# Cross attention: half of the value evacuations of groups 1 to 3 on VectorE instead of ScalarE

### What is the reference?

```python
# cross attention: x is 1 x 256 x 512, the context 1 x 4096 x 512; 16 heads of 32
q = (x @ Wq + bq).reshape(1, B * N, H, hd)
kv = (cond @ Wkv + bkv).reshape(1, -1, 2, H, hd)
k, v = (kv[:, :, 0], kv[:, :, 1])
...
q = _fq_sym(q, axis=-1)
k = _fq_sym(k, axis=-1)
v = _fq_sym(v, axis=2)            # 8 bit, one scale for each column over all 4096 tokens
attn = jnp.einsum('bhqd,bhkd->bhqk', q, k)
attn = jax.nn.softmax(attn.astype(jnp.float32), axis=-1)
attn = _fq_unsigned(attn, axis=-1)
out = jnp.einsum('bhqk,bhkd->bhqd', attn, v)
...
# then a second attention (MLA) and a quantized gated FFN, which the change doesn't touch
```

### What was edited?

Of the eight value steps of groups 1 to 3, the odd ones (twelve in all) are evacuated by VectorE with one `tensor_scalar` of two per-partition scalars, in the same formula. VectorE does it after the bias of the exponential, which is the last work of its slot; in these slots it follows the reciprocal of the row sums, and the next slot's output store follows it. ScalarE skips these steps. The counts of the two semaphores that tell who evacuated a step are adapted.

```diff
+        def evacuated_by_dve(g, j):
+            return g > 0 and j % 2 == 1
+
+        def value_evacuated(g, j):
+
+            if evacuated_by_dve(g, j):
+                return vevd, STEPS // 2 * (g - 1) + j // 2 + 1
+            return vevac, (STEPS + STEPS // 2 * (g - 1) + j // 2 + 1 if g else value_count(g, j))
...
-                    read[bank] = (vevac, value_count(g, j))
+                    read[bank] = value_evacuated(g, j)
...
             def max_values(g, j):
-                n = value_count(g, j)
-                dve.wait_ge(vevac, n)
+                dve.wait_ge(*value_evacuated(g, j))
...
+            def evacuate_values(g, j, bank):
+                dve.wait_ge(vproj, value_count(g, j))
+                dve.wait_ge(vtr, NCH * (g - 1) + j // 2 + 1)
+                dve.tensor_scalar(v32[:, j * TOK:(j + 1) * TOK], ps[:, bank, :], unscale_v[:, j:j + 1],
+                                  bv_sb[:, g:g + 1], ALU.mult, ALU.add).then_inc(vevd, 1)
...
                 if late and s % 2 == 0:
                     out_scale((s - 2) // 2)
+                for g, j, bank in value_steps(s):
+                    if evacuated_by_dve(g, j):
+                        evacuate_values(g, j, bank)
...
                 if s:
                     for g, j, bank in steps:
-                        store_projected_values(g, j, bank)
+                        if not evacuated_by_dve(g, j):
+                            store_projected_values(g, j, bank)
```

More of the change, by code:

```diff
@@ L181, in build @@
         vscale = sem("v_scales")
-        vproj, vevac, vabs, vint, vtr, vsd, vsa = (sem(n) for n in (
-            "v_projected", "v_evacuated", "v_absmax", "v_rounded", "v_turned", "v_stored_by_dve", "v_stored_by_act"))
+        vproj, vevac, vevd, vabs, vint, vtr, vsd, vsa = (sem(n) for n in (
+            "v_projected", "v_evacuated_by_act", "v_evacuated_by_dve", "v_absmax", "v_rounded", "v_turned",
+            "v_stored_by_dve", "v_stored_by_act"))
         skt, sktE = sem("sk_turned"), sem("sk_evacuated")
```

### Where does the old version spend its time?

One profiled execution on the slowest core, in us unless ns is written; L12 is line 12 of the kernel. 1 busy time (PEld: TensorE's weight loads), 2 busy tenths in 40 slices (PEclk: granted clock), 3 DMA queues, 4 the chain that ended last, 5 costly groups with the idle time before them and its releaser, 6 DMA issues. The chain is left out here.

```text
span 582.8 us, 10649 instructions
## 1 busy us (share of the span) xinstructions
PE 531.9 (91%) x4283; PEld 333.8 (57%) x4286; DVE 457.6 (79%) x858; ACT 364.7 (63%) x431; POOL 28.4 (5%) x28
## 2 busy tenths in 40 slices
PE   3999999999899999999998788699999899996995
PEld 2444555543566656665665565488884565652582
DVE  2599999966899989998999797401593889878995
ACT  5624656464799889988998788400343753586342
POOL 0300000000300200030005100000000000000000
PEclk9999999999999999999998788899999999997999
DMA  8723300042345435553556459603938204300000
GB/s 319 264 74 87 130 1 1 0 142 85 119 148 182 165 107 176 166 168 112 160 177 241 170 165 432 265 1 95 319 163 341 106 0 180 111 0 0 2 2 36
DMA packets 20145, 78.84 MB, mean 135 GB/s; under 512 B 2176, under 2 KB 3200, under 8 KB 16896
## 3 DMA queue, kind: packets, MB, share of 16 engines
q1 hardware_dynamic: 20096, 78.16, 37.8%
HBM read 75.27 MB, written 0.79 MB: 131 GB/s over the span
## 5 line engine op out<-in xcount | busy, mean ns | idle before, releaser
L1122 DVE CUSTOM_DVE_ANT_0 arena<-ps,arena 128x1024 f32<-128x1024 f32 x128 | 152.5, 1220 | 16.2 <-issue 7.7
L1530 ACT ACTIVATE arena<-arena,small 128x4096 int16<-128x4096 f32 x32 | 121.5, 3798 | 2.5 <-DVE small L1135 2.4
L600 PE MATMUL ps<-arena 128*128 128x512 f16 x384 | 100.1, 380 | 0.0
L641 PE MATMUL ps<-small,arena 128*128 128x128 bf16 x1024 | 81.7, 225 | 8.1 <-DVE arena L1142 4.8
L566 PE MATMUL ps<-arena 128*128 128x512 f16 x384 | 85.2, 379 | 1.2 <-DVE arena L1053 1.2
L641 PEld LDWEIGHTS ps<-small,arena 128*128 128x128 bf16 x1024 | 61.1, 100 | 17.8 <-issue 6.9
L1537 ACT ACTIVATE arena<-ps 128x512 int32<-128x512 int32 x96 | 56.9, 593 | 21.7 <-PE ps L641 21.3
L815 PE MATMUL ps<-arena 128*128 128x256 f32 (+1 forms) x288 | 67.3, 397 | 0.7 <-ACT arena L1619 0.7
L815 PEld LDWEIGHTS ps<-arena 128*128 128x128 f32 x288 | 55.7, 194 | 11.8 <-issue 3.3
L566 PEld LDWEIGHTS ps<-arena 128*128 128x128 f16 x384 | 37.2, 98 | 43.6 <-issue 1.5
L657 PEld LDWEIGHTS ps<-arena 128*128 128x128 f16 x1024 | 43.0, 97 | 30.1 <-issue 8.2
(11 more groups left out here) (172 smaller groups left out, 729.5 us busy)
## 6 DMA issues: line engine op xcount, KB each, us to landing
arena<-key_scales SPq DMA_DIRECT2D x64, 512.0 KB, 5.0
arena<-in_ctxT SPq DMA_DIRECT2D x8, 1024.0 KB, 6.8
arena<-in_wg SPq DMA_DIRECT2D x4, 1024.0 KB, 7.2
arena<-in_wo SPq DMA_DIRECT2D x2, 2048.0 KB, 11.6
arena<-in_wu SPq DMA_DIRECT2D x4, 1024.0 KB, 6.9
arena<-in_wd SPq DMA_DIRECT2D x4, 1024.0 KB, 5.8
arena<-in_wuq SPq DMA_DIRECT2D x1, 3072.0 KB, 24.9
arena<-in_wkr SPq DMA_DIRECT2D x1, 2048.0 KB, 13.9
```

The costliest lines, as they stand in the source:

```text
L600: last = pe.matmul(ps[:, bank, :], wv16[wpart][:, k, g * P:(g + 1) * P], ctx16[cpart][:, k, tok], start=(k == 0 and i == 0), stop=(k == KC ...
L641: last = pe.transpose(ps[:, bank, :].bitcast(BF16)[:, b * P:(b + 1) * P], p16[u % 2][:, (8 * q + b) * P:(8 * q + b + 1) * P].bitcast(BF16) ...
L1122: dve.tensor_tensor_reduce(sc[:, u % 2, i * SCW:(i + 1) * SCW], ps[:, 2 * (n % 2):2 * (n % 2) + 2, :].rearrange("p a b -> p (a b)"), skb[: ...
L1530: act.activation(p16[u % 2], sc[:, u % 2, :], ACT.Exp, bias=ebias[:, u % 2:u % 2 + 1], scale=sq[:, i:i + 1], accum_out=rsum[:, u:u + 1]).t ...
```

### How long did it take before?

| what | before |
|---|---|
| time, median of 3 runs (range) | 581.57 us (580.71 to 582.5) |
| span of the profiled execution | 582.8 us |
| TensorE products busy | 531.9 us (91%) |
| VectorE busy | 457.6 us (79%) |
| ScalarE busy | 364.7 us (63%) |
| value evacuation of all groups (L1523, ScalarE) | 32 of 776 ns, 24.6 us |
| absolute maximum of the values (L1091, VectorE) | 32 of 677 ns, 21.5 us |

### What was expected?

It took TensorE, VectorE and ScalarE as nearly full, with VectorE gapless in the reciprocal slots. Twelve pairs at 0.4 us made 4.8 us, 3.6 us after absorption at group starts; forecast 585.2 us, between 582.4 and 588.0.

### Did it help?

The edit cost 0.8% of the run time.

The changed kernel takes 587.38 us, the kernel before 582.45 us in the same comparison: a ratio of 1.008, with a 95% interval of 1.006 to 1.0099. Timed again beside the experiments it took 587.0 us against 582.86 us (1.0064, 1.0039 to 1.0089). So the change costs 4 to 5 us.

The account below looks back on a forecast made before the run.

Parts of the forecast that it names:

- 3.6 us were forecast: Over the twelve pairs of slots: 4.8 us longer, of which 3.6 us remain after absorption at group starts.
- the wrong wait: In the pairs of slots: TensorE waiting for a free score bank because VectorE lags behind the scores.
- ScalarE's relief is worth nothing, since it would wait for the turned quarter: Behind ScalarE's twelve evacuations, 9.3 us: without them ScalarE only waits for TensorE's turn; the exponential starts no earlier.
- An evacuation costs VectorE 0.69 us, some 0.6 us in its stream, like a copy of that size: VectorE's twelve 128x512 PSUM reads: each about 0.69 us, some 0.6 us in a full stream, together 7 to 8 us.
- A pair of slots becomes 0.4 us longer: Reciprocal slot plus the other: 0.6 us added less about 0.2 us of gap; twelve pairs make 4.8 us.
- Because VectorE has no gap, lags behind the scores, and TensorE then waits for a free score bank: In slots with the reciprocal: how the evacuation on a gapless VectorE lengthens a pair by 0.4 us.
- The forecast score bank: In the lengthened pairs: the free bank of scores TensorE was to wait for, as VectorE lags; 0.4 us a pair.
- The slots at the start of a group absorb one evacuation in four: Where VectorE waits for TensorE anyway: a good part of one evacuation in four absorbed, 4.8 us becoming 3.6 us.
- The rival: Slots hang on ScalarE: half its 9.3 us returns, less VectorE's cost; about 579 us; faster by over 0.3% got 0.07.

### Why was the prediction right or wrong?

The main cause: each of the twelve evacuations puts 0.71 us into VectorE's order between the last score scaling of a slot and the first of the next, and TensorE, which has no gap in these slots, is stopped for about 0.3 us behind nine of them. In eight of the nine it stops at the one PSUM bank of the values, which it gets back later than from ScalarE: 0.75 us from the turn to the next value product instead of 0.45 us, and 2.7 us of waiting recorded over the 8 places. TensorE can't make this up, since its own work fills the slot: 6.46 us from scores to scores without an evacuation, 6.76 us with one. Where a group ends VectorE has hardly a gap either, and the whole 0.56 us by which the evacuation lengthens VectorE's slot is lost, part of it at the value bank and part at a bank of the scores (0.93 us of waiting instead of 0.68 us).

- The time, 585.2 us between 582.4 and 588.0, slower: right; 587.38 us was measured, 1.008 times before. In the slots in question the kernel lost 3.4 us where 3.6 us were forecast. That the sum came so near is in part luck: it followed the wrong wait, and, as told below, an instruction priced too low met a saving that it didn't count. The rest of the 4 to 5 us is not traced to a place; the interval of the second comparison (1.0039 to 1.0089) holds 3.4 us as well, that of the first (1.006 to 1.0099) begins just above it.
- "ScalarE's relief is worth nothing, since it would wait for the turned quarter": right. With ScalarE's twelve evacuations gone and nobody making them the kernel took 582.91 us against 582.86 us of the kernel before, and ScalarE waited 0.70 us for TensorE's turn in their place.
- "An evacuation costs VectorE 0.69 us, some 0.6 us in its stream, like a copy of that size": too low. It takes 0.79 us, 0.71 us from start to start (170.63 to 171.34 us). Its slot grew by 0.56 us only (7.02 us for 6.46), near the 0.6 us of the forecast, because the evacuation lies where the output store had stood waiting for the reciprocal: the next instruction now starts 0.07 us behind the reciprocal's start instead of 0.19 us. The copy has no operands besides the tile; the evacuation reads a scale and a bias for each partition. The data type isn't the difference: a plain float copy of 128x512 out of PSUM, elsewhere in the kernel, takes 0.69 us too. No run takes the operands away. On ScalarE the same step took 0.78 us where its plain copy of 128x512 took 0.59 us. By the Trainium skill, page "ScalarE: Activation LUTs", section "What ACT_TABLE_LOAD costs", each such operand adds about 93 ns to an activation; the trace agrees for ScalarE, with 593 ns plus two of these against 778 ns.
- "A pair of slots becomes 0.4 us longer", as 0.6 us less a gap of about 0.2 us in the other slot: about right; 13.25 us against 12.91 us, 0.34 us. The other slot gave 0.22 us back. The gap that the prediction reads is 0.13 us, from the end of the store to the scaling; counted from start to start, the way the 0.6 us were, it is 0.19 us (0.37 us from store to scaling against 0.18 us in the full slot).
- "Because VectorE has no gap, lags behind the scores, and TensorE then waits for a free score bank": this step failed in its place and in its reason. In these pairs TensorE waits for the value bank, not for a score bank; only at the start of the next group does it wait longer for a score bank too. And VectorE's full stream, though real (no gap in either slot of the pair after the change), is not the only limit: with twelve maxima taken from VectorE, which left it gaps of 0.34 to 0.55 us, the pairs were still 13.22 us; and before the change the same cut left the slots at 6.46 us, with VectorE waiting 0.55 us for scores. Since ScalarE's relief left them at 6.46 us as well, it was TensorE, not VectorE, that set the slots of before.
- The forecast score bank is the next stop in line. With VectorE's evacuation moved ahead of the bias of the exponential the value bank was free in time, and TensorE waited 0.32 us for the score bank instead; the kernel took 590.52 us. With the same twelve maxima also left out it took 586.1 us, with a like wait of 0.30 us and pairs of 13.28 us. The cost of the evacuation lies in the delay that it puts into VectorE's order, and the bank only decides where TensorE feels it.
- "The slots at the start of a group absorb one evacuation in four": right. There, in the second slot, VectorE waited 0.25 us and then 0.55 us for TensorE before the change; after it, the evacuation lies in these gaps, and the slot is 9.10 us long in both kernels.
- The rival, an earlier exponential and about 579 us, didn't happen: after the change the exponential starts at 171.00 us behind the store of a quarter, which had waited 0.70 us for its turn. That is 0.59 us behind the slot's first scores, where it was 0.61 us before.

That one bank serves all value steps is why TensorE stops there first. The Trainium skill says on its page "Perfetto Trace Analysis", section "Matmuls", that independent groups of products should rotate through several PSUM banks, so that the evacuation of one overlaps the products of the next. The trace agrees in so far as the single bank stopped TensorE for 0.34 us at each of 8 hand-overs. Whether a second one would have paid is not shown: where the bank was free in time the score banks stopped TensorE by as much. A second value bank wasn't tried, as all eight are taken.

### What carries over to other kernels?

When work moves from one engine to another, ask when it hands back what it reads, not only how long it takes: an evacuation that runs later in its engine's order holds its PSUM bank longer, and an engine with no gap of its own (here TensorE) pays for that at once. Two engines that are busy 95% of a stretch (TensorE and VectorE here) don't tell which one sets the pace; take a few us from one of them and look whether the length of a slot moves, as it did not here (6.46 us with VectorE relieved, and with ScalarE relieved). And when a wait is removed, look for the next one of the same length before expecting the time back: here a pair took 13.25 us with VectorE full and the value bank late, 13.22 us with the bank late alone, and 13.28 us with the bank free in time and the score banks late.

### What did the runs show of the hardware?

VectorE's evacuation of 128x512 with a scale and a bias for each partition took 0.79 us, 0.1 us more than its plain copy of the same size out of PSUM (0.69 us); placed right behind the maximum of the scores, it took 0.81 us. A reciprocal and the store that uses it, with nothing between them, started 0.19 us apart; the evacuation, put between them, started 0.07 us behind the reciprocal, so that some 0.1 us of it was free in the changed order and not in the earlier one (VectorE's slot 7.02 us against 7.17 us).
